# The MLP convolution of one chunk moved whole to VectorE, that of the other three to all sixteen TensorE tiles

### Which function is being tuned?

```python
def block(x):
    h = ln(x) * ln1_w
    out = x + elgca_attn(h)                       # depthwise conv, channel softmax
    m = ln(out) * ln2_w
    h = gelu(conv1x1(m, fc1_w) + fc1_b)           # 32 -> 128 channels
    h = h + gelu(depthwise3x3(h, pos_w) + pos_b)  # the MLP convolution
    return out + conv1x1(h, fc2_w) + fc2_b        # 128 -> 32 channels

def pixel_attention(X):
    q, k, v = Wq X + bq, Wk X + bk, Wv X + bv     # per image, 256 pixels
    a = softmax(q^T k, over the query pixels)
    return X + a v
```

### What was edited?

Chunk 1's MLP convolution is done by VectorE alone, as two pairs of groups whose steps alternate. The convolutions of chunks 0, 2 and 3 are done by TensorE alone, with all four groups, sixteen tiles, in each tap. The pixel attention takes the chunks in the order 0, 2, 1, 3. The hidden activations of chunks 1 and 2 are made earlier, four slots of probabilities are held in place of two, keys are written slot by slot, and ScalarE's program has 13 table loads in place of 15. The diff is cut to its core.

```diff
-UNIT_ROWS = ROWS + SIDE
...
-PROBS = 2
+PROBS = 4
...
-ON_PE = (0, 1, 2)
-ON_DVE = 3
-FC2_ORDER = (ON_DVE,) + ON_PE
+ON_DVE = 1
+ON_PE = (0, 2, 3)
+PIXEL_ORDER = (0, 2, 1, 3)
+UNIT_ROWS = 2 * SIDE + 2
+UNIT_STEPS = 2 * 9
...
-        acc = sb("acc", [P, 2 * len(ON_PE), BANK])
-        unit = sb("unit", [P, 2, 2 * ROWS * SIDE])
+        acc = sb("acc", [P, 2 * G, BANK])
+        unit = sb("unit", [P, G, 2 * ROWS * SIDE])
...
         def acc_buf(k, g):
-            if g == ON_DVE:
-                return unit[:, k % 2, 0:2 * ROWS * SIDE].rearrange("p (t n) -> p t n", t=2)[:, :, 0:NPIX]
-            return slots(acc[:, len(ON_PE) * (k % 2) + g, :])
+            return acc[:, G * (ON_PE.index(k) % 2) + g, :]
+
+        def unit_buf(lo, hi):
+            return unit[:, lo:hi, :].rearrange("p u (t n) -> p u t n", t=2)[:, :, :, 0:NPIX]
...
-                    for g in ON_PE:
+                    for g in range(G):
...
+            def fc2_units(k, bank):
+
+                for g in range(G):
+                    pe.wait_ge(unit_gelu, g // 2 + 1)
+                    last = pe.matmul(ps[quadrant(g), bank, :], c3("fc2_w"), unit_buf(g, g + 1)[:, 0, :, :],
                                      start=False, stop=True)
                 last.then_inc(fc2_done, 1)
...
-            attn_conv_taps(1, 5, 9, HIGH)
-
+            attn_conv_taps(1, 5, 7, HIGH)
+            pe.wait_ge(normed[1], 2)
+            pe.wait_ge(hid_gelu, 1)
+            fc1(1, 0, 0)
+            fc1(1, 1, 1)
+            attn_conv_taps(1, 7, 8, HIGH)
             pe.wait_ge(hid_gelu, 2)
+            fc1(1, 2, 2)
+            fc1(1, 3, 3)
+            attn_conv_taps(1, 8, 9, HIGH)
+
+            pe.wait_ge(hid_gelu, 4)
             conv_taps(0, 0, 1, LOW)
             pe.wait_ge(attn_gelu, 4)
-            fc1_all(1, HIGH)
+            mix(1, HIGH)
...
-            fc1(2, 2, 0)
-            fc1(2, 3, 1)
+            fc1_all(2, HIGH)
+            conv_taps(0, 8, 9, LOW)
+
+            pe.wait_ge(hid_gelu, 6)
+            conv_taps(2, 0, 1, HIGH)
+            pe.wait_ge(conv_gelu, 1)
+            fc2_hidden(0, 0)
+            conv_taps(2, 1, 2, HIGH)
+            fc2_conv(0, 0)
+            conv_taps(2, 2, 3, HIGH)
+            values(0, 1)
             queries(0, (2, 3))
-            conv_taps(1, 3, 4, HIGH)
...
+            conv_taps(2, 8, 9, HIGH)
+            pe.wait_ge(exp_done, 5)
+            weighted_values(0, 0)
+            pe.wait_ge(normed[1], 4)
+            pe.wait_ge(exp_done, 8)
+            fc1(3, 0, 2)
+            fc1(3, 1, 3)
+            weighted_values(1, 1)
             pe.wait_ge(y_ready, 1)
+            fc1(3, 2, 0)
             pe.wait_ge(y_ready, 2)
+            fc1(3, 3, 1)
+
+            pe.wait_ge(conv_gelu, 5)
+            fc2_hidden(2, 4)
...
+            fc2_hidden(1, 6)
+            pe.wait_ge(hid_gelu, 8)
+            conv_taps(3, 0, 1, LOW)
+            values(2, 5)
+            fc2_units(1, 6)
+            key_slot(4, 4)
+            conv_taps(3, 1, 2, LOW)
+            pe.wait_ge(X_ready, 3)
+            queries(2, (6, 7))
+            pe.wait_ge(v_ready, 2)
+            key_slot(5, 5)
+            pe.wait_ge(q_ready, 2)
+            pe.wait_ge(k_ready, 4)
+            scores(4, range(G), HIGH)
+            conv_taps(3, 2, 4, LOW)
...
+            conv_taps(3, 5, 7, LOW)
+            pe.wait_ge(exp_done, 13)
+            values(1, 4)
+            pe.wait_ge(exp_done, 14)
+            key_slot(2, 5)
+            pe.wait_ge(exp_done, 16)
             queries(1, (6, 7))
...
+            pe.wait_ge(v_ready, 3)
+            key_slot(3, 4)
+            conv_taps(3, 7, 8, LOW)
+            pe.wait_ge(q_ready, 3)
+            pe.wait_ge(k_ready, 6)
             scores(2, range(G), HIGH)
+            conv_taps(3, 8, 9, LOW)
+            pe.wait_ge(exp_done, 17)
+            weighted_values(4, 4)
+            pe.wait_ge(exp_done, 18)
+            weighted_values(5, 5)
+            pe.wait_ge(exp_done, 20)
+            scores(3, (2, 3), HIGH)
+            pe.wait_ge(y_ready, 4)
             scores(3, (0, 1), HIGH)
...
+            pe.wait_ge(conv_gelu, 10)
+            fc2_hidden_slots(3, (0, 1))
+            fc2_conv_slots(3, (0, 1))
+            pe.wait_ge(X_ready, 4)
...
+            def unit_act(g):
+                act.wait_ge(unit_step, UNIT_STEPS * (g // 2 + 1))
+                both = unit_buf(g, g + 2)
+                act.activation(both, both, ACT.Gelu).then_inc(unit_gelu, 1)
...
+            hidden(1, 0, (0, 1))
+            hidden(1, 2, (2, 3))
...
+            hidden(2, 0, (4, 5))
+            hidden(2, 2, (6, 7))
             conv_act(0, LOW)
             act.preload_act_table_set(exp_tables)
+            key_slot(0, 0)
+            key_slot(1, 1)
             pixel_exp(0, LOW)
             pixel_exp(1, LOW)
             act.preload_act_table_set(gelu_tables)
+            conv_act(2, HIGH)
+            hidden(3, 0, (2, 3))
+            hidden(3, 2, (0, 1))
...
+            unit_act(0)
+            unit_act(2)
             act.preload_act_table_set(exp_tables)
+            key_slot(4, 4)
+            key_slot(5, 5)
+            pixel_exp(4, HIGH)
+            pixel_exp(5, HIGH)
+            key_slot(2, 5)
+            key_slot(3, 4)
             pixel_exp(2, HIGH)
             act.preload_act_table_set(gelu_tables)
+            conv_act(3, LOW)
             act.preload_act_table_set(exp_tables)
+            pixel_exp(3, HIGH, (2, 3, 0, 1))
+            key_slot(6, 3)
+            key_slot(7, 1)
+            pixel_exp(6, LOW)
+            pixel_exp_by_tokens(7, HIGH)
...
-            def conv_unit(k, lo, hi):
-
-                sums = unit[:, k % 2, 0:UNIT_ROWS * SIDE].rearrange("p (y s) -> p y s", s=SIDE)
-                if lo == 0:
-                    dve.wait_ge(hid_gelu, 2 * k + 2)
-                    if k >= 2:
-                        dve.wait_ge(fc2_done, k - 1)
-                for i in range(lo, hi):
+            def conv_steps(lo, hi):
+
+                for n in range(lo, hi):
+                    both, within = divmod(n, UNIT_STEPS)
+                    i, g = within // 2, 2 * both + within % 2
+                    if within == 0:
+                        dve.wait_ge(hid_gelu, G // 2 * ON_DVE + both + 1)
                     tap = TAP_ORDER[i]
+                    dy, dx = TAPS[tap]
                     weight = c3("unit_taps")[:, tap:tap + 1]
-                    dy, dx = TAPS[tap]
-                    at = h_first(k, ON_DVE) * IMAGE + INNER + dy * ROW + dx
+                    at = h_first(ON_DVE, g) * IMAGE + INNER + dy * ROW + dx
                     source = hpad[:, at:at + UNIT_ROWS * ROW].rearrange("p (y s) -> p y s", s=ROW)[:, :, 0:SIDE]
+                    sums = unit[:, g, 0:UNIT_ROWS * SIDE].rearrange("p (y s) -> p y s", s=SIDE)
                     if i == 0:
-                        ins = dve.tensor_scalar(sums, source, weight, c3("pos_b")[:, 0:1], ALU.mult, ALU.add)
+                        dve.tensor_scalar(sums, source, weight, c3("pos_b")[:, 0:1], ALU.mult, ALU.add
+                                          ).then_inc(unit_step, 1)
                     else:
-                        ins = dve.scalar_tensor_tensor(out=sums, in0=source, scalar=weight, in1=sums,
-                                                       op0=ALU.mult, op1=ALU.add)
-                    if i < 8:
-                        link(ins)
-                    else:
-                        ins.then_inc(unit_done, 1)
+                        dve.wait_ge(unit_step, n - 1)
+                        dve.scalar_tensor_tensor(out=sums, in0=source, scalar=weight, in1=sums,
+                                                 op0=ALU.mult, op1=ALU.add).then_inc(unit_step, 1)
...
-            conv_unit(0, 0, 7)
+            dve.wait_ge(unit_border_zeroed, 3)
+            conv_steps(0, 6)
             residual(2, HIGH)
             residual(3, HIGH)
-            conv_unit(0, 7, 9)
+            conv_steps(6, 13)
             normalise(2)
+            conv_steps(13, 14)
             normalise(3)
-            conv_unit(1, 0, 6)
-            finish_block(0, 3)
+            conv_steps(14, 23)
...
+            conv_steps(30, 36)
+            finish_block(2, 4)
+            values(2, 5)
+            finish_block(1, 6)
+            queries(2, (6, 7))
+            maxima(4, range(G), HIGH, 4)
+            maxima(5, (0, 1), HIGH, 5)
+            scale_values(4)
+            maxima(5, (2, 3), HIGH, 6)
+            values(1, 4)
+            scale_values(5)
             queries(1, (6, 7))
+            maxima(2, range(G), HIGH, 7)
...
+            maxima(3, (2, 3), HIGH, 8)
+            maxima(3, (0, 1), HIGH, 9)
             scale_values(2)
-            conv_unit(2, 7, 8)
-            maxima(3, (2, 3), HIGH, 6)
-            conv_unit(2, 8, 9)
-            finish(2, 3)
-            conv_unit(3, 0, 2)
+            finish_block_slot(6, 0)
+            finish_block_slot(7, 1)
+            query_slot(6, 2)
+            query_slot(7, 0)
+            values(3, 2)
```

(199 more changed lines are left out.)

142 lines of the change are left out of this document (27 added, 115 removed).

### What did one profiled run look like?

One profiled execution on the slowest core, in us unless ns is written; L12 is line 12 of the kernel. 1 busy time (PEld: TensorE's weight loads), 2 busy tenths in 40 slices (PEclk: granted clock), 3 DMA queues, 4 the chain that ended last, 5 costly groups with the idle time before them and its releaser, 6 DMA issues.

```text
span 138.0 us, 5412 instructions
## 1 busy us (share of the span) xinstructions
PE 115.0 (83%) x2464; PEld 56.4 (41%) x2464; DVE 79.6 (58%) x156; ACT 89.7 (65%) x206; POOL 2.3 (2%) x24
## 2 busy tenths in 40 slices
PE   0496998899989999999788999799899795985261
PEld 0142876665514753246233236343235333453120
DVE  0019941534193829725799733888873887259731
ACT  3178938586639289481989635889901889938920
POOL 5010000000000000000000000000000000000000
PEclk9999999999999999999999999999999999999855
DMA  3950000000000000000000200000020000200011
GB/s 73 304 207 5 5 5 0 5 5 5 5 5 0 7 7 5 0 0 5 0 5 0 76 5 0 5 0 5 1 75 5 0 5 0 76 5 2 0 38 38
DMA packets 1750, 3.40 MB, mean 25 GB/s; under 512 B 320, under 2 KB 576, under 8 KB 1728
## 3 DMA queue, kind: packets, MB, share of 16 engines
q1 hardware_dynamic: 1584, 3.03, 6.5%
q10 hardware_dynamic: 144, 0.03, 0.2%
HBM read 2.01 MB, written 1.05 MB: 22 GB/s over the span
## 4 chain that ended last, share of the span: by engine, by line
PE 63%; DVE 14%; ACT 12%; issue 4%; DMA 4%; SPq 0%; ACTq 0%; DVEq 0%
PE ps L332 15%; PE ps L262 9%; ACT prob L681 8%; PE ps L406 7%; PE ps L419 6%; DVE smax L888 5%; PE ps L317 5%; DMA x<-x_in 4%; PE ps L376 3%; PE ps L251 3%; PE ps L399 2%; ACT hpad L639 2%; DVE unit L846 2%; PE ps L345 2%; PE ps L229 2%
## 5 line engine op out<-in xcount | busy, mean ns | idle before, releaser
L332 PE MATMUL ps<-hpad,third 32*32 32x480 f32 (+2 forms) x864 | 40.5, 562 | 1.1 <-issue 0.7
L681 ACT ACTIVATE prob<-ps,smax 128x256 f32<-128x256 f32 x56 | 25.7, 479 | 12.6 <-DVE smax L888 12.6
L846 DVE SCALAR_TENSOR_TENSOR unit<-hpad,third,unit 128x544 f32<-128x544 f32 x32 | 25.0, 781 | 0.6
L888 DVE TENSOR_REDUCE smax<-ps 128x2 f32<-128x512 f32 x32 | 20.2, 684 | 5.3 <-PE ps L406 5.2
L332 PEld LDWEIGHTS ps<-hpad,third 32*32 32x32 f32 x864 | 14.2, 103 | 15.6 <-issue 12.1
L406 PE MATMUL ps<-rstd,swapped 32*128 32x256 f32 x128 | 12.5, 399 | 3.7 <-ACT prob L681 2.4
L639 ACT ACTIVATE hpad<-ps,third 128x1024 f32<-128x1024 f32 x8 | 8.7, 1116 | 9.4 <-PE ps L317 9.4
L419 PE MATMUL ps<-prob,v_tok 128*32 128x256 f32 x128 | 10.3, 446 | 5.2 <-ACT prob L668 3.3
L262 PE MATMUL ps<-npad,second 32*32 32x240 f32 (+2 forms) x576 | 13.3, 367 | 0.8 <-issue 0.5
L406 PEld LDWEIGHTS ps<-rstd,swapped 32*128 32x128 f32 x128 | 7.9, 184 | 9.9 <-ACT prob L681 7.2
L681 ACT ACTIVATION_READ_ACCUMULATOR prob<-ps,smax 128x1 f32 x56 | 11.8, 211 | 0.0
(11 more groups left out here) (87 smaller groups left out, 131.7 us busy)
## 6 DMA issues: line engine op xcount, KB each, us to landing
x<-x_in SPq DMA_DIRECT2D x4, 256.0 KB, 5.6
y<-m SPq DMA_DIRECT2D x3, 256.0 KB, 2.4
third<-third_in SPq DMA_DIRECT2D x1, 456.5 KB, 6.9
second<-second_in SPq DMA_DIRECT2D x1, 453.5 KB, 5.9
y<-m SPq DMA_DIRECT2D x2, 128.0 KB, 1.9
first<-first_in ACTq DMA_DIRECT2D x1, 33.0 KB, 4.3
```

The source lines that it names most:

```text
L332: last = pe.matmul(inside(pixels(ps[quadrant(rotated(r, g)), banks[g], :]), tap), c3("taps")[quadrant(r), tap * C:(tap + 1) * C], inside(p ...
L681: last = act.activation(prob[:, G * (s % PROBS) + g, jt * NPIX:(jt + 1) * NPIX], ps[:, banks[q], jt * NPIX:(jt + 1) * NPIX], ACT.Exp, bias ...
L846: ins = dve.scalar_tensor_tensor(out=sums, in0=source, scalar=weight, in1=sums, op0=ALU.mult, op1=ALU.add)
L888: dve.tensor_reduce(smax[:, s, 2 * q:2 * q + 2], ps[:, banks[q], :].rearrange("p (j i) -> p j i", j=2), AX_X, ALU.max, negate=True).then_i ...
```

### What were the times without the change?

| | before |
|---|---|
| device time, median of 2 | 141.16 us (140.14 to 142.18) |
| device time of the profiled execution | 139.81 us |
| its span | 138.0 us |
| TensorE busy | 115.0 us (83%) |
| ScalarE busy | 89.7 us (65%) |
| VectorE busy | 79.6 us (58%) |
| granted TensorE clock, mean | 0.971 |

### Faster or slower?

Run time went down by 5.0%.

| | before | after |
|---|---|---|
| device time, median | 140.93 us (139.83 to 142.38, 10 runs) | 134.05 us (133.01 to 137.46, 11 runs) |
| ratio after / before | | 0.9499 (95% interval 0.9456 to 0.9542) |
| TensorE busy (profiled execution) | 115.0 us | 109.6 us |
| VectorE busy | 79.6 us | 77.3 us |
| ScalarE busy | 89.7 us | 87.1 us |

The kernel became 5.0% faster, about 7.0 us of 140.93. Some executions of a kernel run longer, most of them at a lower granted clock: medians count all executions, ratios and intervals only the others (at 0.933 to 0.957 for the changed kernel), so a ratio is not the quotient of two medians, and the profiled execution of the changed kernel, 137.46 us at 0.914, is one of the long ones.

What follows compares the result with a forecast made beforehand. TensorE was taken to bound the first two turns of pixel attention. Taps 4.9 us plus tables 2.6 minus waits 4 gave 3.5 us, counted as 4 because some waits hide behind each other: 137.0 us, between 132.5 and 142.5.

Steps and rivals of the forecast that it cites:

- a term for the table loads: ScalarE loads two tables fewer, 2 x 1.28 = 2.6 us, part of it on the path.
- one for the taps: TensorE's MLP convolution, 36 taps of twelve tiles to 27 of sixteen at 1.1 us: 34.6 - 29.7 = 4.9 us less.
- The prediction's first step: TensorE bounds the first two turns of pixel attention, busy for 20.21 of 22 us and 19.70 of 21 us.
- by its busiest tile: TensorE's MLP convolution: a sixteen-tile tap takes about 1.0 us, so the convolution falls from 34.6 us to 27.
- by its columns: TensorE's MLP convolution: a sixteen-tile tap takes 32 x 40 ns = 1.28 us, so nothing is saved.
- One reading behind the 1.1 us: The attention convolution's tap, 32 records with half the columns in 0.73 us, lies between the two tap-cost readings.
- VectorE's finish of chunks 0 and 2: All 36 VectorE steps stand ahead of the third turn, so TensorE waits for each finish, about 1 us each.
- the 2 us at the second slot's exponentials: While ScalarE does these and the four GELUs behind them, TensorE has no tap to fill in: some 2 us.
- about 4 us for waits: Given back on TensorE: waits for VectorE's two finishes and for ScalarE's exponentials and GELUs, 4 us subtracted.

### Why the prediction held, and which of its terms were wrong

The prediction was 137.0 us, between 132.5 and 142.5, faster by over 2% with 0.54; the kernel took 134.05 us against 140.93, ratio 0.9499 (0.9456 to 0.9542). Direction and range held; the forecast gain of 2.9% was too small, and the sum behind it put the gain partly in the wrong place. That the range held is in part luck: a term for the table loads that was about 2 us too large made up for one for the taps that was 2 us too small, and the width of the range covered a term that was missing.

**The main cause.** The change moves a chunk's finish out of the way of the next turn (a turn is the pixel attention of one chunk). In the kernel before, a chunk's finish, which is GELU behind a table load, fc2, the sum and then the projections, stands between every two turns. In the change chunk 1, done by VectorE, is finished together with chunk 2, ahead of the second turn, so the third turn's projections only wait, by the diff, for the exponentials of the second to free their PSUM banks. The stretch from the start of the second turn's scores to that of the third's fell from 20.64 to 12.70 us, and 7.3 of these 7.9 us stand between the last exponential of the second turn and the scores of the third. In the kernel before these 10.2 us pass (95.38 to 105.56):

```profile
95.17 0.21 ACT L681 ACTIVATION_READ_ACCUMULATOR prob<-ps,smax 128x1 f32 x1
105.56 1.15 PE L406 MATMUL ps<-rstd,swapped 32*128 32x256 f32 x16
```

and in the change 2.9 us (102.00 to 104.90):

```profile
101.79 0.21 ACT L692 ACTIVATION_READ_ACCUMULATOR prob<-ps,smax 128x1 f32 x1
104.90 1.15 PE L417 MATMUL ps<-rstd,swapped 32*128 32x256 f32 x16
```

With that finish alone put back between the two turns, and every tap and step as in the change, they were 8.5 us again (99.40 to 107.93), the stretch was 18.37 us long, and the kernel took 139.14 us, ratio 0.9833 (0.9714 to 0.9952): 4.7 of the 7.0 us are gone. The next stretch gains 1.8 us (15.37 in place of 17.14); the first scores start 1.25 us later (64.25 against 63.00) and the stretch behind them is 1.65 us longer (23.57 in place of 21.92, at full clock). Together that is 6.8 us, about the 7.0 measured.

**TensorE's tap time is needed as well, but gains only in the new order.** The prediction's first step was that TensorE bounds these turns, as it is busy for 20.21 of 22 us there. With nine taps of zero weights more, the change took 140.23 us, ratio 0.9871: 5.2 us. In the other direction, the kernel before without eight of its taps, 7.8 us of TensorE, took 141.67 us against 140.61 (ratio 1.0014, 0.9966 to 1.0062). So in the old order it is not TensorE alone that bounds them: the first two scores of a turn stayed 3.9 us apart, as ScalarE's exponentials stand between them, TensorE waited 1.77 us there in place of 0.77, and later its clock fell. The two losses of 5.2 and 4.7 us add to 9.9 us, more than the 7.0 gained; so they are not two shares of it, and how they combine was not measured.

**The tap.** The prediction left open whether a tap costs by its busiest tile or by its columns and took 1.1 us; it measured 1.05 us (three taps in 3.14 us), against 0.96 to 1.00 for twelve tiles. TensorE's convolution so falls from 36 x 0.98 = 35.3 to 27 x 1.05 = 28.4 us, 6.9 in place of the 4.9 us of the sum: the term was sized low. With the fourth group on the first one's tiles, the same columns took 1.62 us a tap, so columns are not what a tap costs; two matmuls on the busiest tiles cost 1.65 times as much as one, not twice. One reading behind the 1.1 us was wrong: the attention convolution's tap, 0.73 us for half the columns, was said to lie between the two readings, but at half the columns these give 0.96 / 2 = 0.48 and 32 x 20 ns = 0.64 us, so it lies above both. The Trainium skill, "TensorE: Matmul & The Clock Gate", section "Part 3: Packing small matmuls — row/col tiling", has tiles of the array work side by side, with a measured speedup of 10.6 for sixteen of them; the trace agrees as far as it goes, four tiles more for 0.07 us more.

**The tables.** Two table loads less were counted at up to 2.6 us. Put back behind the second turn, they lengthened their stretch by 0.7 us (13.41 against 12.70), as ScalarE in the change waits there for keys in any case, 1.15 and 0.38 us. This term was too large by about 2 us; the timing of that run is not sharp enough to say more.

**The waits.** The prediction expected TensorE to wait about 1 us each for VectorE's finish of chunks 0 and 2, behind the 36 steps. In the change at full clock (the execution of 133.77 us, with two table loads that stand later) VectorE reached the finish of chunk 0 early and waited 1.27 us for TensorE's fc2. That of chunk 2 did start behind the steps, at 81.71 us, about 1 us after fc2 had ended (79.61 + 1.04):

```profile
59.12 0.75 DVE L868 SCALAR_TENSOR_TENSOR X<-ps,third,res 128x512 f32<-128x512 f32 x1 [1.27 <-PE ps L373]
77.54 4.26 DVE L863 SCALAR_TENSOR_TENSOR unit<-hpad,third,unit 128x544 f32<-128x544 f32 x6
81.71 0.75 DVE L868 SCALAR_TENSOR_TENSOR X<-ps,third,res 128x512 f32<-128x512 f32 x1
```

But TensorE had a tap to do in that time and shows no gap:

```profile
79.61 1.04 PE L373 MATMUL ps<-acc,third 128*32 128x512 f32 x8
81.44 1.16 PE L339 MATMUL ps<-hpad,third 32*32 32x512 f32 x32
82.53 1.16 PE L410 MATMUL ps<-third,X 128*128 128x128 f32 x8
```

Of the 2 us at the second slot's exponentials, gaps of 0.86 and 0.40 us appeared. So the sum subtracted about 4 us for waits of which about 1.3 us came.

**What the sum lacked.** It priced work by engine, taps and tables, and set waits against them. It had no term for which finish stands between which turns, and that was worth 4.7 us. Nor did it count on freeing VectorE in the later turns. In the old order that gained little: the kernel before without its twelve late steps took 139.86 us, ratio 0.9893 (0.9785 to 1.0001), and without both these and the eight taps 139.55 us, 0.9952 (0.9877 to 1.0028). Twelve steps put into the later turns of the change cost 3.2 us (137.38 us, ratio 0.9726), but three of them, 2.4 us, stood in the chain at a place where the kernel before has none.

**What stays open.** In the two trials that relieved TensorE in the old order, part of the relief went to the lower clock (by estimates 3.4 and 1.7 us in their profiled executions), so what they would gain with the clock held is an estimate too: 1.3 to 2.1 us for the eight taps alone. A trial with TensorE kept busy in those gaps was not made. The other parts of the change, four slots of probabilities, keys written slot by slot and the earlier hidden activations, were not tried by themselves.

### What carries over to other kernels?

Before pricing a change by the busy time it saves, cut the trace from one recurring point to the next (here from scores to scores) and ask which chain of stages stands in the cut; a stage that is moved out of the cut can shorten it by most of its length (here a finish, 4.7 us), while work taken from an engine that only fills the cut's waits may count for nothing. Here the work that one engine did alone, off to the side, let one turn follow another directly, so the order of the turns belongs in the sum. Test a relief in both directions: put back into the new kernel, and taken from the old one; for TensorE's taps the answers were 5.2 us and nothing.

### What did the runs show of the hardware?

Less work was followed by a lower clock. Without eight taps TensorE was busy for 4.39 of 5.90 us, with waits of 0.79 and 0.69 us among the scores, and the granted clock of the 7.3 us after that was 0.54 on the mean, so for most of them at the lower of its two levels, 1.2 in place of 2.4 GHz. The kernel before, busy for 19.34 of 20.64 us in the same stretch, kept 1.00. It was not this one execution alone: the mean clock was 0.888 to 0.943 in all ten of the kernel without the taps, and 0.945 to 0.973 in the 13 of the kernel before that were timed beside them. What wait is enough, the runs do not show. In the same execution a single wait of 1.77 us in the first turn was followed by 1.00, and the changed kernel, behind the same wait of 0.85 or 0.86 us, went on at 0.50 from 80 to 84 us in its profiled execution and at 1.00 in that of its copy with two table loads put in later. The Trainium skill, "TensorE: Matmul & The Clock Gate", section "A second HAM failure mode: psum-queue depth-cycling", tells of a kernel that idles briefly between groups of matmuls, so often that its clock swings; this trace agrees in part, with two such waits ahead of the lower clock and other waits that did not lower it.

A tap on the tiles: 24 records on twelve tiles took 0.96 to 1.00 us, 32 on sixteen 1.05, and 32 on twelve 1.62.
